# An embedding tower with gathers: a turn moved ahead of a gram, weights loaded in pieces, three gathers paced by other stages

## What was changed

It has four parts. The second turn of tile 2 comes ahead of tile 1's first half gram, instead of behind it. The weights of layer 1 are loaded in one piece for the bottom features and three pieces (one per block of 128 rows), behind tables 6, 7, 8 and 9; `W_top2` is laid out on the host as 128 partitions by 4 by 256 and follows the last table. Gather 36 gets a wait (11 hot tables done). Gather 58 loses its wait for 17 turns, and gather 59 waits for these 17 turns instead of for the second layer of tile 1.

```diff
-PACE.update({37: ("turn", 10), 39: ("gram", 1), 40: ("turn", 11), 41: ("gram", 2), 42: ("gram", 3),
-             43: ("turn", 13), 45: ("gram", 4), 46: ("l1", 1), 47: ("turn", 14), 48: ("l1", 2), 49: ("turn", 15),
-             50: ("l2", 1), 51: ("gram", 5), 52: ("l3", 1), 53: ("l1", 3), 54: ("turn", 16), 55: ("gram", 6),
-             57: ("l1", 4), 58: ("turn", 17), 59: ("l2", 2)})
+PACE.update({36: ("hot", 11), 37: ("turn", 10), 39: ("gram", 1), 40: ("turn", 11), 41: ("gram", 2),
+             42: ("gram", 3), 43: ("turn", 13), 45: ("gram", 4), 46: ("l1", 1), 47: ("turn", 14), 48: ("l1", 2),
+             49: ("turn", 15), 50: ("l2", 1), 51: ("gram", 5), 52: ("l3", 1), 53: ("l1", 3), 54: ("turn", 16),
+             55: ("gram", 6), 57: ("l1", 4), 59: ("turn", 17)})
...
-    out += [gram[0][0], turn[2][0], gram[0][1], merge[0], gram[1][0], turn[2][1], turn[2][2], gram[1][1]]
+    out += [gram[0][0], turn[2][0], gram[0][1], merge[0], turn[2][1], gram[1][0], turn[2][2], gram[1][1]]
...
-            for i in range(5, NO):
-                load_table(i)
-            sp.dma_start(w1p_sb[:], w1p).then_inc(w1_in, 16)
+
+            load_table(5)
+            load_table(6)
             sp.dma_start(w1b_sb[:], w1b).then_inc(w1_in, 16)
-            sp.dma_start(w2_sb[:], w2.rearrange("(k p) n -> p k n", p=P)).then_inc(w2_in, 16)
+            for n in range(NBLK):
+                load_table(7 + n)
+                sp.dma_start(w1p_sb[:, n, :], w1p[:, n, :]).then_inc(w1_in, 16)
+            load_table(10)
+            sp.dma_start(w2_sb[:], w2).then_inc(w2_in, 16)
             sp.dma_start(small_sb[:], small).then_inc(small_in, 16)
...
-                    pe.wait_ge(w1_in, 32)
+                    pe.wait_ge(w1_in, 16 * (NBLK + 1))
...
-        "W_top2": inputs["W_top2"],
+        "W_top2": _np.asarray(inputs["W_top2"]).reshape(C1, P, H2).transpose(1, 0, 2),
```

## The computation

```python
# 26 tables of 128 columns, 1000 to 125000 rows, float32; ids (512, 26)
e = jnp.stack([tbl_f[ids[:, f]] for f in range(26)], axis=1)
all_emb = jnp.concatenate([r_bottom_output[:, None, :], e], axis=1)   # 512 x 27 x 128
gram = jnp.einsum('bfd,bgd->bfg', all_emb, all_emb)
z = gram[:, triu_i, triu_j]                                          # 351 pairs
h = jnp.concatenate([z, r_bottom_output], axis=1)                    # 479
h = jnp.maximum(h @ W_top1 + b_top1, 0.0)                            # 479 x 512
h = jnp.maximum(h @ W_top2 + b_top2, 0.0)                            # 512 x 256
y = h @ W_top3                                                       # 256 x 1
```

## Baseline

| what | before |
|---|---|
| median of 3 runs | 117.48 us (117.22 to 118.66) |
| the profiled execution | 117.3 us |
| its span | 115.4 us |
| TensorE matmul busy | 101.1 us (88%) |
| VectorE, ScalarE, GpSimd busy | 73.3, 61.2, 62.8 us |
| DMA | 14.52 MB, 126 GB/s over the span |

### Its profile

The page is one execution under the profiler, slowest core; times in us unless marked ns, Lnnn a source line. Parts: engine busy times, 40 slices in busy tenths (PEclk is TensorE's granted clock), DMA queues, the critical chain, the costliest instruction groups (busy, mean ns, idle before and its releaser), DMA issues.

```text
span 115.4 us, 2503 instructions
## 1 busy us (share of the span) xinstructions
PE 101.1 (88%) x972; PEld 84.8 (74%) x972; DVE 73.3 (64%) x162; ACT 61.2 (53%) x148; POOL 62.8 (54%) x69
## 2 busy tenths in 40 slices
PE   5999999999995999999089794989895999899891
PEld 2377888888883788887089692978793899799791
DVE  4599999999992999999005495732250842259321
ACT  4347509997708999513055685650460823258240
POOL 5777747877746777787364356375474663000000
PEclk9999999999999999999958999999999999999999
DMA  1879888978877189931100101012011110000000
GB/s 37 226 250 356 280 203 329 302 284 214 244 281 266 53 214 395 347 97 45 45 23 23 51 23 51 23 48 68 28 45 45 28 45 23 23 9 0 0 6 1
DMA packets 6494, 14.52 MB, mean 126 GB/s; under 512 B 1809, under 2 KB 2321, under 8 KB 6482
## 3 DMA queue, kind: packets, MB, share of 16 engines
q1 hardware_dynamic: 4562, 10.42, 27.4%
q0 software_dynamic: 1920, 3.94, 12.2%
HBM read 14.35 MB, written 0.00 MB: 124 GB/s over the span
## 4 chain that ended last, share of the span: by engine, by line
PE 67%; ACT 8%; issue 8%; another core or an unknown queue 7%; DVE 5%; DMA 2%; POOLq 0%; DVEq 0%; ACTq 0%
PE gram_ps L618 16%; PE gram_ps L581 11%; PE gram_ps L586 10%; PE mlp_ps L692 6%; PE mlp_ps L644 4%; PE turn_ps L562 4%; PE turn_ps L599 4%; DVE z_sb L291 4%; PE mlp_ps L581 3%; PE mlp_ps L586 3%; DMA emb<-in_tbl_dram,ids_sb 2%; ACT upper_sb L444 2%; PE mlp_ps L623 2%; ACT embT L460 2%
## 5 line engine op out<-in xcount | busy, mean ns | idle before, releaser
L415 POOL DMA_INDIRECT emb<-in_tbl_dram,ids_sb x60 | 61.4, 1023 | 34.1 <-issue 13.6
L291 DVE COPY z_sb<-gram_ps 32x128 f32<-32x128 f32 (+1 forms) x64 | 17.0, 266 | 21.3 <-PE gram_ps L618 20.4
L529 DVE TENSOR_SCALAR hot<-ids_bc,row_f 125x1024 fp32r<-125x1024 int32 x43 | 29.9, 755 | 0.1
L618 PE MATMUL gram_ps<-embT 128*64 128x56 f32 x512 | 20.5, 235 | 7.7 <-issue 4.3
L618 PEld LDWEIGHTS gram_ps<-embT 128*64 128x64 f32 x512 | 18.1, 149 | 10.3 <-issue 10.0
L291 ACT COPY z_sb<-gram_ps 32x128 f32<-32x128 f32 (+1 forms) x64 | 15.6, 244 | 12.9 <-PE gram_ps L618 12.3
L581 PE MATMUL gram_ps<-hot,upper_sb 125*128 125x512 f32 x64 | 18.4, 434 | 1.4 <-issue 1.4
L581 PEld LDWEIGHTS gram_ps<-hot,upper_sb 125*128 125x128 f32 x64 | 12.8, 206 | 4.6 <-issue 2.0
L586 PE MATMUL gram_ps<-hot,lower_sb 125*128 125x512 f32 x64 | 16.0, 392 | 0.0
L536 DVE TENSOR_TENSOR lower_sb<-tbl_sb,upper_sb 125x1024 fp32r<-125x1024 f32 (+2 forms) x13 | 13.7, 1068 | 2.5 <-issue 2.5
L586 PEld LDWEIGHTS gram_ps<-hot,lower_sb 125*128 125x128 f32 x64 | 12.2, 191 | 2.8 <-DVE lower_sb L536 0.2
(11 more groups left out here) (60 smaller groups left out, 77.5 us busy)
## 6 DMA issues: line engine op xcount, KB each, us to landing
tbl_sb<-in_hot_tables_dram SPq DMA_DIRECT2D x9, 512.0 KB
ids_bc<-in_ids_t_dram SPq DMA_DIRECT2D x10, 256.0 KB
emb<-in_tbl_dram,ids_sb POOLq DMA_INDIRECT x60, 2.4
w1p_sb<-in_w_pairs_dram SPq DMA_DIRECT2D x1, 768.0 KB
tbl_sb<-in_hot_tables_dram SPq DMA_DIRECT2D x1, 640.0 KB
tbl_sb<-in_hot_tables_dram SPq DMA_DIRECT2D x2, 256.0 KB, 2.7
w_sb<-in_W_top_dram SPq DMA_DIRECT2D x1, 512.0 KB
bot_sb<-in_bottom_t_dram SPq DMA_DIRECT2D x1, 256.0 KB
```

What stands on the lines that cost most here:

```text
L291: last = copy(dst.rearrange("p w b (k q) -> p w b k q", k=2), own)
L415: pool.indirect_dma_start(emb[:, t % 2, s, :], None, tbls[f], bass.IndirectOffsetOnAxis(ids_sb[:, t, f:f + 1], 0))\
L529: nc.vector.tensor_scalar(hot[0:OP, blocks(i, NHOT, r, 2), :], ids_bc[0:OP, a, :, :], rows[0:OP, r:r + 1], None, ALU.is_equal).then_inc(ho ...
L618: last = nc.tensor.matmul(out, own.rearrange("p j s -> p (j s)"), windows, start=True, stop=True)
```

## Expected

It took the hot-table stage as bound by TensorE and DMA together, then a chain of TensorE work with short copies. From 117.5 us it took 0.5 us (last gather) and 0.6 us (hole): 116.4 us, range 113.8 to 118.0 us.

## Timing with the edit

The edit cost 0.98% of the run time.

The changed kernel takes 118.68 us (median of 19 runs), the kernel before, run beside it, 117.86 us: a ratio of 1.0098, with a 95% interval of 1.0061 to 1.0134. It is about 1% slower. The forecast was 116.4 us, with a range up to 118.0 us. The profiled execution took 118.55 us, its span is 116.7 us (before: 115.4). All ratios here leave disturbed executions out, so they can differ from the quotient of the medians, and the profiles of two experiments (held_back and end_alone, spans 119.5 and 118.0 us) are of such executions, so only distances within them are read.

What follows compares the result with a forecast made beforehand.

Steps and rivals of the forecast that it cites:

- Released by an earlier stage, gather 59 lands 1.5 us sooner and 0.5 us go.: At the end: TensorE waited 0.49 us for the last gather; released earlier it lands 1.5 us sooner, saving 0.5 us.
- the late signal of the last table: After the hot tables: ScalarE copies the last hot pair only at 57.48 us, after 4.42 us of unnamed idle time.
- A gather may have a share in the late release at the join, and up to 3 us can go.: Before tile 0's first gram: if the gather in flight from 55.12 us shares in the late release, up to 3 us go.
- the join: Place between the hot tables and tile 0's first gram at 58.11 us, with the longest hole, 3.38 us.
- chance decides much: On the late release before the first gram: one earlier late release is of the same kind, so the gain is uncertain.
- 0.6 us as the expected part of the hole.: Gain counted in the sum for the 3.38 us hole before tile 0's first gram: 0.6 us.
- The moved turn is worth zero, within 0.3 us.: Tile 2's second turn costs TensorE the same 0.5 us elsewhere; the gram behind still waits for copies of 2.23 us.
- The weights in pieces wait for nobody and bring nothing.: Weights loaded from 22 us on: a 256 KB piece delays a table 0.9 us, nothing waits, no gain.
- The strongest way to the other side: Weight pieces push tables 8 to 10 late; the hot stage loses 0.9 us twice, giving 118.8 us.

Runs made afterwards that it cites:

- held_back: The kernel before with gathers 34, 35 and 36 held until hot table 11 is done; 120.36 us, ratio 1.0013 to the kernel before.
- end_alone: The kernel before with only the new waits of gathers 58 and 59; 118.09 us, ratio 1.0068 to the kernel before.

## Looking back

### Why the prediction was wrong

**The main cause.** The change issues the last gather (number 59) 0.2 us after TensorE ends layer 2 of tile 1, and TensorE's signal of that layer then reaches ScalarE 2.2 us after that issue. ScalarE's relu starts 2.4 us after the last matmul instead of 1.0 us, and TensorE waits 1.21 us at layer 3. The kernel before, with nothing changed but the waits of the last two gathers, took 1.0068 of its time (interval 1.0046 to 1.0091); the changed kernel with these waits put back came down from 1.0098 to 1.0014 (0.9969 to 1.0059). In three kernels with the new waits the stretch from tile 3's second turn to its first gram is 9.26 to 9.28 us; in five with the old ones it is 8.56 to 8.76 us. With gathers 58 and 59 both kept back until layer 2 was done, ScalarE followed that layer after 0.04 us, and the stretch was 8.53 us.

**"Released by an earlier stage, gather 59 lands 1.5 us sooner and 0.5 us go."** This is the step that failed, and its sign was wrong. The wait of 0.49 us for the gather did go. But the old wait, for layer 2 to be done, also kept the gather from being in flight when that layer's signal was due, and this was worth more. The net is 0.7 us lost between the two traces (9.28 less 8.56 us). The forecast had the means to see it: it suspected a gather in flight behind the late signal of the last table, and did not ask where the change puts other gathers into such a place.

**"A gather may have a share in the late release at the join, and up to 3 us can go."** The traces fit this and do not show it. Before, ScalarE's copy came 2.36 us after the gather issued at 55.12 us. After the change that gather is held, and the copy came 1.83 us after the one ahead of it (54.43 us), 1.22 us sooner than before; TensorE waited 2.02 us instead of 3.38 us. With gathers 34 to 36 held until table 11 was done, the copy followed 0.04 us after the last product, and TensorE waited 0.24 us. But with only the turn moved, which leaves everything up to there as it was, a gather issued 0.66 us before the last product ended was in flight, and the copy still came after 0.03 us. So at this place the same code is late in one execution and on time in another, as the forecast allowed when it said that chance decides much; what share the gather has stays open.

**"0.6 us as the expected part of the hole."** The hole shrank by more than that, and it was worth nothing: the first half gram started 1.22 us sooner, and nothing of it was left at 65.4 us. The half gram at full clock took 4.28 us with holes of 0.37 and 1.09 us, where in the kernel before it took about 3.2 us with holes of 0.20 and 0.42 us. The granted clock is not the difference: both kernels have one half gram at a clock near the 1.2 GHz level, before the first one (0.53 of 2.4 GHz, 3.58 us), after the second one (0.60 from 61.17 to 65.40 us, 3.66 us). Over eight of the kernels traced the first half gram starts anywhere from 54.52 to 58.23 us, and ScalarE starts on the result of the second one at 65.34 to 66.10 us, latest in the kernel that had started first (in the ninth, with three gathers held, at 67.92 us). With the weights in pieces and gather 36's wait as the only parts left, the time was 1.0005 of that before (0.9962 to 1.0048). So the start of the first gram does not set the time; what paces this stage, and why TensorE's matmuls have these holes, stays open.

**"The moved turn is worth zero, within 0.3 us."** By the traces it costs 0.5 us. The forecast had the half gram behind it waiting for copies. TensorE has no idle time in that stretch, and VectorE's copies of the half gram before ended at 67.61 us (65.39 + 2.22), when tile 1's second half gram began only at 68.55 us. It began at 68.07 us in the kernel before. From ScalarE's first copy of tile 0's second half gram to the start of tile 1's second half gram, four kernels with the moved turn take 3.16 to 3.18 us and four with the old order 2.66 to 2.68 us (the ninth, with three gathers held, had a clock of 0.75 there and took 3.55 us). The same 64 matmuls and seven transposes take longer when the turn stands between the half grams: in one batch the seven transposes take 0.98 us, as four and three they take 0.66 and 0.55 us, and the half gram between them takes up the rest. The measured times say the same only weakly: the turn moved alone gave 1.0013 (0.9969 to 1.0056), and put back in the changed kernel it brought 1.0098 down to 1.0043 (0.9998 to 1.0088). A cost of 0 to 0.5 us fits both. Why the same work takes longer there was not tested.

**"The weights in pieces wait for nobody and bring nothing."** This held. The changed kernel has a DMA share of 0.34 from 46 to 48 us, where it was 1.03, and the tables' products keep their times to 0.2 us (the last four transposes start at 54.27 us, before at 54.12 us). The strongest way to the other side that the forecast named, tables pushed late by the pieces, did not happen; the loss came from a place for which it had only a gain.

The four parts by what was measured: the last gathers' waits +0.7 to 0.8 us (0.0068 of 117.9 us is 0.8 us), the turn 0 to +0.5 us, the weights and gather 36 together zero within 0.6 us. Their sum lies near the measured 1.0098, which is 1.2 us. A part of the distance to the forecast is no part of the change: the forecast started from 117.5 us, and the kernel before, run beside the changed one, took 117.86 us.

### What to carry to other kernels

A wait that seems only to delay a transfer may be what keeps a critical signal clear of it. Before an indirect DMA is released sooner, look at which signal of TensorE falls into the 2.2 us behind its new issue and who waits for that signal. A hole whose releaser the profile calls "remote", on an engine that waits only for TensorE, can be the mark of such a meeting; read where the last gather was issued before it. And a stage that starts sooner is a gain only if the next one still ends sooner: follow both traces to the first common landmark before counting it.

### What the runs showed of the hardware

- TensorE's signals can come late when they meet gathers of GpSimd. In eight of nine kernels the signal of tile 1's layer 2 was 1.0 to 2.4 us late, and ScalarE started 2.02 to 2.22 us after the issue of the last gather; in all eight a gather had been issued 1.0 us before the last matmul ended, and in the three late by 2.4 us another one followed before the signal was out. In the ninth, where the last gather was 2.3 us old at the end of the matmuls, there was no lateness (0.04 us).
- In the changed kernel that signal comes at 97.74 us, just after the last packet of gather 59 has ended (97.67 us) and just before the gather's own updates arrive (97.76 to 98.01 us). So it is let go when the gather is nearly through; that the one holds the other is a reading of this order.
- The 2.0 to 2.2 us from issue to signal are close to the time of a gather itself: issue to landing has a median of 2.4 us on the page of the profile. The Trainium skill, page "DMA: Bandwidth & Descriptors", section "Anatomy of one DMA — SWDGE (gpsimd) path", puts about 2.0 us of a DMA that GpSimd issues down to a fixed cost, most of it the receipt of the write. The profile's 2.4 us for a whole gather is in line with it; that this receipt is what TensorE's signal waits behind, no run here shows.
- Not every signal is held: in the kernel before, ScalarE's relu of layer 1 started at 91.87 us, 0.6 us after a gather's issue at 91.29 us, and at the join two kernels with a gather in flight had the last table's signal on time (0.03 us with the turn alone moved). What tells the held signals from the others stays open.
- The half grams mostly have their holes where gathers are in flight: with none, the two half grams of tile 3 take 3.95 us for 128 matmuls (100.15 us before); tile 1's second half gram, with three, took 4.7 us for 64. An exception is the first half gram before: two gathers go out around it, its clock is 0.53, and it has no hole. This is a reading of the traces and was not tested by itself.
